# A macaron block of routed experts and linear attention on one core: routed down projection in split half precision, and the sums of two norms as accumulating ScalarE passes

**Trace summary.** The page is one execution under the profiler, slowest core; times in us unless marked ns, Lnnn a source line. Parts: engine busy times, 40 slices in busy tenths (PEclk is TensorE's granted clock), DMA queues, the critical chain, the costliest instruction groups (busy, mean ns, idle before and its releaser), DMA issues.

```text
span 1279.5 us, 23262 instructions
## 1 busy us (share of the span) xinstructions
PE 991.1 (77%) x7488; PEld 696.8 (54%) x7488; DVE 788.2 (62%) x2485; ACT 412.1 (32%) x737; POOL 695.5 (54%) x684
## 2 busy tenths in 40 slices
PE   2767986889957876989867899778787997877560
PEld 1434663565835544657755576456465675656450
DVE  5855554979655875875247697554587885324233
ACT  5332441445313532423213354112233533212110
POOL 2766445764156885274256334754667455355555
PEclk9888988999979887999878899888988999878875
DMA  8668689673266632337777535764876346679974
GB/s 241 203 182 165 131 217 201 141 177 105 66 150 140 152 99 87 79 103 188 170 166 179 132 83 106 175 188 134 208 154 164 94 92 185 163 184 246 225 194 139
DMA packets 337989, 198.58 MB, mean 155 GB/s; under 512 B 251728, under 2 KB 319952, under 8 KB 337872
## 3 DMA queue, kind: packets, MB, share of 16 engines
q1 hardware_dynamic: 312432, 129.84, 41.8%
q0 software_dynamic: 24576, 67.14, 20.6%
q10 hardware_dynamic: 864, 0.12, 0.1%
HBM read 47.05 MB, written 92.27 MB: 109 GB/s over the span
## 4 chain that ended last, share of the span: by engine, by line
PE 51%; issue 18%; DVE 11%; another core or an unknown queue 7%; POOL 6%; DMA 3%; ACT 2%; SPq 1%; ACTq 0%; POOLq 0%; DVEq 0%
PE ps L1029 11%; PE ps L962 10%; PE ps L922 5%; PE ps L924 5%; PE ps L926 5%; PE ps L1063 3%; PE ps L895 2%; PE ps L893 2%; PE ps L894 2%; POOL xsB L835 2%; DVE acc L1254 2%; PE ps L954 1%; POOL y_got L852 1%; PE ps L958 1%
## 5 line engine op out<-in xcount | busy, mean ns | idle before, releaser
L922 PE MATMUL ps<-xq,w_hi 128*128 128x128 f16 x1248 | 238.2, 231 | 45.2 <-issue 37.8
L926 PE MATMUL ps<-xq,w_lo 128*128 128x128 f16 x1248 | 239.1, 231 | 35.7 <-issue 35.6
L924 PE MATMUL ps<-xq,w_hi 128*128 128x128 f16 x1248 | 238.9, 231 | 29.5 <-issue 29.2
L1227 DVE SCALAR_TENSOR_TENSOR hid<-ps,hid 128x512 f32<-128x512 f32 x144 | 97.2, 678 | 220.2 <-remote 112.3
L962 PE MATMUL ps<-wd,hid 128*128 x624 | 175.1, 425 | 33.2 <-ACT y_sb L1146 11.2
L1129 ACT ACTIVATE hid<-ps 128x512 f32<-128x512 f32 x144 | 85.1, 591 | 328.1 <-remote 185.2
L852 POOL DMA_INDIRECT y_got<-ysB,y_pos x128 | 124.9, 975 | 99.3 <-DVE acc L1254 50.4
L835 POOL DMA_INDIRECT xsB<-rows,pos x128 | 131.6, 1028 | 79.3 <-DVE pos L1384 43.1
L835 POOL DMA_INDIRECT xsA<-rows,pos x128 | 132.1, 1032 | 74.2 <-DVE pos L1384 38.8
L1254 DVE SCALAR_TENSOR_TENSOR acc<-y_got,share,acc 128x256 f32<-128x256 f32 x256 | 127.8, 507 | 58.3 <-DMA y_got<-ysB,y_pos 31.2
L962 PEld LDWEIGHTS ps<-wd,hid 128*128 128x128 f32 x624 | 128.0, 213 | 65.4 <-issue 47.2
(11 more groups left out here) (138 smaller groups left out, 1804.4 us busy)
## 6 DMA issues: line engine op xcount, KB each, us to landing
ysA<-y_sb SPq DMA_DIRECT2D x36, 512.0 KB
ysB<-y_sb SPq DMA_DIRECT2D x36, 512.0 KB
acc<-in_x_dram SPq DMA_DIRECT2D x16, 512.0 KB
out_dram<-acc SPq DMA_DIRECT2D x16, 512.0 KB
xsA<-zeros SPq DMA_DIRECT2D x36, 128.0 KB
xsB<-zeros SPq DMA_DIRECT2D x36, 128.0 KB
acc<-in_w_chunks_dram SPq DMA_DIRECT2D x10, 256.0 KB, 4.7
xq<-xsA SPq DMA_TRANSPOSE x156
```

What stands on the lines that cost most here:

```text
L922: nc.tensor.matmul(half, w_hi[2 * k + b][:, cols], hi, start=(j == 0 and k == 0), stop=False, skip_group_check=True)
L924: nc.tensor.matmul(half, w_hi[2 * k + b][:, cols], lo, start=False, stop=False, skip_group_check=True)
L926: mm = nc.tensor.matmul(half, w_lo[2 * k + b][:, cols], hi, start=False, stop=(j == many - 1 and k == KC - 1), skip_group_check=True)
L1227: v.scalar_tensor_tensor(out=hid[:, i % N_HID, some], in0=ps[:, bank_of("gate_up", key, 1), some], scalar=W_UNSCALE, in1=hid[:, i % N_HID, ...
```

**Timings so far.**

| what | us |
|---|---|
| timed runs | 1128.15, 1133.9, 1135.17; median 1133.9 |
| span of the profiled execution | 1279.5 |
| PE busy in it | 991.1 |
| DVE busy | 788.2 |
| POOL busy | 695.5 |
| ACT busy | 412.1 |
| granted TensorE clock, mean | 0.891 |

**Computes.**

```python
x = x + 0.5 * ffn(layernorm(x))     # "A"
x = x + attn(layernorm(x))          # linear attention with decay
x = x + 0.5 * ffn(layernorm(x))     # "B", the same weights
# ffn: a shared SwiGLU (hidden 256) for all tokens, and 8 experts (hidden 128)
scores = sigmoid(x @ gate_weight.T)
topk_w, topk_idx = top_k(scores, 2)           # normed to sum one, times 2.5
hmid = silu(x @ w_gate[e].T) * (x @ w_up[e].T)
y = hmid @ w_down[e].T                        # only for the two chosen experts
out = sum_k topk_w[k] * y[topk_idx[k]] + shared_out
```

**Change tried.** Four things. The routed `down` works as the shared one does: the hidden values of every chunk are split by `hidden_hi` and `hidden_lo`, the routed down weights are kept as two half precision halves (made at the start from a staging area in acc), and each block takes three products in place of the one in float32. The ring of hid has 3 buffers in place of 4 and is given back by `hidden_lo`; the ring of split halves has 3 in place of 2 and serves all chunks. The sums of the first and third norm move from DVE (`stats`) to ACT (`sums`): four passes with an accumulated sum, one small instruction, four passes of squared distance from the mean, one small instruction; they write their main output into norm32, so `sums` waits where `norm` did. The planner gets other lengths and lags, and all its parameters and offsets are new (rows of PACE to G_LAG below; the offsets of LATER went from within 80 us to within 935 us, T_LATER from within 22 to within 1063, A_LATER from within 29 to within 953, B_LATER from within 75 to within 641, G_LATER from within 26 to within 591). With EB_GAP below zero the quads of a group in B have falling due times, and two places that took quad 0 for the first of a group now look the first up.

```diff
-N_ROWS, N_XT, N_XQ, N_Y, N_HID, N_SPLIT = 3, 2, 4, 3, 4, 2
+N_ROWS, N_XT, N_XQ, N_Y, N_HID, N_SPLIT = 3, 2, 4, 3, 3, 3
...
-    PACE = 32.3
-    FIRST_A = 6.9
-    FIRST_T = 111.2
-    A_LEAD = 243.5
-    A_GAP = 25.5
-    E_LEAD = 33.4
-    B_LAG = 73.4
-    EB_LAG = 59.1
-    E_GAP = 6.2
-    EB_GAP = 8.4
-    G_LAG = 84.0
+    PACE = 24.7
+    FIRST_A = 38.4
+    FIRST_T = -117.6
+    A_LEAD = 164.4
+    A_GAP = -45.2
+    E_LEAD = 196.3
+    B_LAG = 33.7
+    EB_LAG = 105.9
+    E_GAP = 20.2
+    EB_GAP = -0.8
+    G_LAG = 159.0
...
-        add("act", "w_hi", (i, 0), 1.8, at, [("w_hi", (last_split, 0)), ("load_w", (i - 1,)) if i > 1 else None])
-        add("dve", "w_lo", (i, 0), 2.2, at, [("w_hi", (i, 0)), ("w_lo", (last_split, 0))])
+        add("act", "w_hi", (i, 0), 1.8 if i == 1 else 2.9, at, [("w_hi", (last_split, 0)), ("load_w", (i - 1,)) if i > 1 else None])
+        add("dve", "w_lo", (i, 0), 2.2 if i == 1 else 3.4, at, [("w_hi", (i, 0)), ("w_lo", (last_split, 0))])
+        if n != "2":
+            add("act", "sums", (n, s), 4.2, at, after + [("rstd", (n, s - 1)) if s else None],
+                not_before=at - 5 if n == "1" and group_of("A", s) >= 2 else 0.0)
+            add("pool", "rstd", (n, s), 1.62, at + 2, [("sums", (n, s)), ("norm", (n, s - 1)) if s else None])
+            return
-        add("pool", "rstd", (n, s), 1.4, at + 2, [("stats", (n, s)), ("norm", (n, s - 1)) if s else None])
+        add("pool", "rstd", (n, s), 1.62, at + 2, [("stats", (n, s)), ("norm", (n, s - 1)) if s else None])
-        add("pool", "route_exp", (f, s), 1.7, at + 21, [("top2", (f, s))])
+        add("pool", "route_exp", (f, s), 1.95, at + 21, [("top2", (f, s))])
-            add("pool", "scatter", (f, s, j), 2.3, at + 26, [("places", (f, s))], lag=2.5)
+            add("pool", "scatter", (f, s, j), 2.6, at + 26, [("places", (f, s))], lag=2.5)
-        if what == "S":
-            add("act", "hidden_hi", key, 0.63, at + 3, [("gated", key)])
-            add("dve", "hidden_lo", key, 0.72, at + 4, [("hidden_hi", key)])
-            add("pe", "down", key, 1.47, at + 5, [("hidden_lo", key)])
-        else:
-            add("pe", "down", key, 0.48 * blocks_of(f, a, b), at + 4, [("gated", key)])
+        add("act", "hidden_hi", key, 0.63, at + 3, [("gated", key)])
+        add("dve", "hidden_lo", key, 0.72, at + 4, [("hidden_hi", key)])
+        add("pe", "down", key, 1.47 if what == "S" else 0.33 * blocks_of(f, a, b), at + 5, [("hidden_lo", key)])
-                [("tails", (f, g)), ("table_out", (f, g))] + scattered, lag=1.8)
+                [("tails", (f, g)), ("table_out", (f, g))] + scattered, lag=2.2)
-            add("act", "evac", key, 1.1, at + gap * q + 8, [("down", key)])
+            add("act", "evac", key, 1.0, at + gap * q + 8, [("down", key)])
-            add("pool", "gather", (f, s, h), 2.4, at + h,
-                [("y_store", (f, g, QUADS[f, g] - 1)), ("y_places", (f, g))], lag=2.0)
+            add("pool", "gather", (f, s, h), 2.53, at + h,
+                [("y_store", (f, g, q)) for q in range(QUADS[f, g])] + [("y_places", (f, g))], lag=3.2)
...
-        if name == "norm" and key[0] != "2":
+        if name == "sums":
-            gone(("norm", ("1" if key[0] == "A" else "3", key[1])), "norm", 0)
+            gone(("sums", ("1" if key[0] == "A" else "3", key[1])), "norm", 0)
-        elif name == "hidden_lo" or name == "down" and key[0] == "E":
+        elif name == "hidden_lo":
-        wd = sb("wd", [P, 2, NE * P])
+        wd_hi = sb("wd_hi", [P, 2, NE * P], F16)
+        wd_lo = sb("wd_lo", [P, 2, NE * P], F16)
-        w_stage = acc[:, NSEQ // 2:, :, :].rearrange("p s j c -> p (s j c)")[:, 0:NCH * GU]\
-            .rearrange("p (c u n) -> p c u n", c=NCH, u=4)
+        second_half = acc[:, NSEQ // 2:, :, :].rearrange("p s j c -> p (s j c)")
+        w_stage = second_half[:, 0:NCH * GU].rearrange("p (c u n) -> p c u n", c=NCH, u=4)
+        wd_stage = second_half[:, NCH * GU:NCH * GU + NE * C].rearrange("p (h n) -> p h n", h=2)
...
-            pool.wait_ge(const_set, 7)
+            pool.wait_ge(const_set, 8)
-                pool.wait_ge(var_done[n], 2 * k)
+                pool.wait_ge(var_done[n], 2 * k if n == "2" else k)
-                n_quads = quad_no[f, g_no, QUADS[f, g_no] - 1] + 1
+                n_quads = last_quad[f, g_no] + 1
...
-                if what == "S":
-                    pe.wait_ge(hi_done, shared_no[key] + 1)
-                    pe.wait_ge(lo_done, shared_no[key] + 1)
-                else:
-                    pe.wait_ge(gated_done, i + 1)
-                if what == "E" and which[1] == 0:
-                    for part in (1, 2):
-                        pe.wait_ge(wd_in[part], 16 * (SPLITS[part][1] - SPLITS[part][0]))
+                pe.wait_ge(hi_done, i + 1)
+                pe.wait_ge(lo_done, i + 1)
-                b = i % N_HID
-                many = NT if what == "S" else blocks_of(f, *which)
+                n, many = i % N_SPLIT, NT if what == "S" else blocks_of(f, *which)
-                        n, cols = shared_no[key] % N_SPLIT, slice(which[1] * P, (which[1] + 1) * P)
-                        nc.tensor.matmul(half, hid_h[:, n, tok], ws_hi[:, :, cols], start=(first and j % 2 == 0),
-                                         stop=False, skip_group_check=True)
-                        nc.tensor.matmul(half, hid_l[:, n, tok], ws_hi[:, :, cols], start=False, stop=False,
-                                         skip_group_check=True)
-                        mm = nc.tensor.matmul(half, hid_h[:, n, tok], ws_lo[:, :, cols], start=False,
-                                              stop=(last and j % 2 == 1), skip_group_check=True)
+                        cols, w, w_rest = slice(which[1] * P, (which[1] + 1) * P), ws_hi, ws_lo
-                        cols = bass.ds(expert_cols[key][j], P)
-                        mm = nc.tensor.matmul(half, hid[:, b, tok], wd[:, :, cols], start=(j % 2 == 0),
-                                              stop=(j % 2 == 1 or j == many - 1), skip_group_check=True)
+                        cols, w, w_rest = bass.ds(expert_cols[key][j], P), wd_hi, wd_lo
+                    nc.tensor.matmul(half, hid_h[:, n, tok], w[:, :, cols], start=(first and j % 2 == 0),
+                                     stop=False, skip_group_check=True)
+                    nc.tensor.matmul(half, hid_l[:, n, tok], w[:, :, cols], start=False, stop=False,
+                                     skip_group_check=True)
+                    mm = nc.tensor.matmul(half, hid_h[:, n, tok], w_rest[:, :, cols], start=False,
+                                          stop=(last and (j % 2 == 1 or j == many - 1)), skip_group_check=True)
...
+                    if i > 1:
+                        act.wait_ge(wd_in[i - 1], 16 * (last - first))
+                        ins = nc.scalar.activation(wd_hi[:, :, first * P:last * P], wd_stage[:, :, first * P:last * P],
+                                                   ACT.Copy, scale=W_SCALE)
-                    old = chunks[i - N_HID]
-                    if old[0] == "S":
-                        act.wait_ge(lo_done, shared_no[old] + 1)
-                    else:
-                        act.wait_ge(down_done, i + 1 - N_HID)
+                    act.wait_ge(lo_done, i + 1 - N_HID)
-                i, n = chunk_no[key], shared_no[key]
+                i, some = chunk_no[key], slice(0, slots_of(*key))
-                if n >= N_SPLIT:
-                    act.wait_ge(down_done, chunk_no[shared[n - N_SPLIT]] + 1)
-                nc.scalar.copy(hid_h[:, n % N_SPLIT, :], hid[:, i % N_HID, :]).then_inc(hi_done, 1)
+                if i >= N_SPLIT:
+                    act.wait_ge(down_done, i + 1 - N_SPLIT)
+                nc.scalar.copy(hid_h[:, i % N_SPLIT, some], hid[:, i % N_HID, some]).then_inc(hi_done, 1)
-                    nc.scalar.copy(y_sb[:, n % N_Y, 2 * b:2 * b + many, :].rearrange("p j c -> p (j c)"),
-                                   ps[:, bank_of("down", key, b), 0:many * C]).then_inc(evac_done, 1)
+                    nc.scalar.activation(y_sb[:, n % N_Y, 2 * b:2 * b + many, :].rearrange("p j c -> p (j c)"),
+                                         ps[:, bank_of("down", key, b), 0:many * C], ACT.Copy, scale=W_UNSCALE)\
+                        .then_inc(evac_done, 1)
+
+            def sums(n, s):
+                if n == "1":
+                    act.wait_ge(x_in[s % 4], 16 * (s // 4 + 1))
+                else:
+                    act.wait_ge(out_resid_done, val("out_resid", s, per=NT))
+                if s > 0:
+                    act.wait_ge(rstd_done[n], s)
+                if row_no["A" if n == "1" else "B", s] > 0:
+                    act.wait_ge(row_lo_done, row_no["A" if n == "1" else "B", s])
+                for j in range(NT):
+                    ins = nc.scalar.activation(norm32[:, j, :], acc[:, s, j, :], ACT.Copy,
```

(31 more changed lines are left out.)

50 lines of the change are left out of this document (28 added, 22 removed).

**Effect.** Change in run time: -1.3%.

The changed kernel takes 1117.53 us (median of 4 runs, 1109.64 to 1119.44) against 1131.66 us (4 runs) of the kernel before: a ratio of 0.9865, with a 95% interval from 0.9821 to 0.9909. It is faster, by 14 us (1.35%, clear of noise but small) where 44 had been forecast. It lies inside the stated range of 1045 to 1140, but the gain is a third of the forecast's.

A forecast was written before the change was run, and what follows sets the result against it. PE was taken as nearest to a bound, with the bound changing between stretches. From 1133.9 us, terms -25, +8, -1, +6, +2.5 and -35 gave 1089.4, say 1090 us; range 1045 to 1140.

The forecast's parts named there:

- What bounds the kernel: Whole kernel: PE nearest to a bound, busy 77% and 51% of the chain, with the bound changing between stretches.
- Routed down on PE, -25 us: Routed down: three half precision products per block save 36 us of PE at mean clock; 70% reaches the end.
- hidden_hi and hidden_lo, +8: Routed chunks, between gated and down: the added splits make PE wait, +8 us, bounds 0 and +14 with cover.
- 9 predicted: DVE: statistics leave, hidden_lo and weight halves come; 9 us less work, -1 us at the end.
- Sums on ACT, +6 and +2.5: First and third norm: ACT rises to about 611 us, costing +6 us (0 to +20), and +2.5 in the head.
- The new order, -35: Planner's order: a guessed third of PE's 124 us of waits goes, -35 us, bounds -85 and +50.
- The argument from truer lengths of scatters and gathers: Planner lengths: the old order did not know of 41 us of POOL time over 128 pairs each.
- -9.5 us for the tasks: All terms except the new order: -25, +8, -1, +6 and +2.5 us.
- second rival: Planner's order gives nothing, leaving -9.5 us: 1124 us, chance 0.16; its sign is PE's waits as long as before.
- The third: ACT's list: sums ahead of silu or hidden_hi holds PE up; slower, 1177 us, chance 0.12.
- The fourth: ACT: Square needs another function table than silu, two loads per set; 1125 us, chance 0.03.
- the saving of 43 us: Routed down: a skill page's spacing, estimated as 98 ns per product, would save 43 us instead of 32; not adopted.

The follow-up runs named there:

- before_again: The kernel before, without an edit, profiled a second time: 1129.68 us, profiled span 1127.9 us.
- s1: Changed kernel in its own order, two of three half precision products left out of each routed down block: 1113.93 us.
- s4: Kernel before in its own order, routed down computed for 128 of its 256 output channels: 1125.58 us.
- s3: Changed kernel, routed rows fetched by plain copies instead of transposes, and two of three products left out of each routed down block: 1062.89 us.
- e3: Both task changes (routed down, sums) on the kernel before, with its old offsets, parameters and lengths of other tasks: 1193.41 us, ratio 1.0532.
- s5: Changed kernel with the accumulating passes of sums over 64 of the 256 channels: 1111.77 us.

**Why the prediction was right or wrong.**

**What bounds the kernel: wrong.** The prediction took the 112 us of issue gaps as the profile's own, which before_again bears out, and then still used shares of the chain from that same profile, and its clock. In a clean profile PE had 20% of the chain, not 51%, and SPq and POOL together 36%.

**Routed down on PE, -25 us: the failed step.** The size of the work was right: 33.7 us less PE busy against 36 predicted, a product at 0.110 us. (32 us at full clock are 34 at the 0.936 of the clean profile; the 36 came from the 0.891 of the disturbed one. The 51% of it are 18 us, not the 16 that the prediction gives.) The part of it that was to reach the end, 70%, taken between PE's share of the chain and its busy share, was wrong. In a fixed order it is 5% (s1) or 8% (s4), and even without the transposes 5 to 8% (s3). With the order fitted to the tasks again it may come back: 1.9% is 21 us, close to the predicted 25, but with an error of about 11, and for the down projection with or without the sums.

**hidden_hi and hidden_lo, +8: too much.** PE waited for hidden_lo for 5.2 us in all, against 19.6 for the shared chunks alone in the clean profile of before. The rate of the shared chunks did not carry over: PE waited in 4 of 144 chunks. It depends on the order, though: under the old plan (e3) PE waited 22.7 us for hidden_lo and 3.7 for hidden_hi. DVE is 15.0 us less busy (802.0 to 787.0; 9 predicted).

**Sums on ACT, +6 and +2.5: the work about right, its effect open.** ACT went from 410.5 to 584.5 us, where 611 was predicted. The set on the timeline of ACT (start, length, instruction):

```profile
406.42 0.42 ACT L1161 ACTIVATE norm<-acc 128x256 f32<-128x256 f32 x1 [2.56 <-DVE acc L1512]
406.74 0.19 ACT L1161 ACTIVATION_READ_ACCUMULATOR norm<-acc 128x1 f32 x1
406.84 0.40 ACT L1161 ACTIVATE norm<-acc 128x256 f32<-128x256 f32 x1
...
408.39 0.51 ACT L1168 ACTIVATE norm<-acc,less_mean 128x256 f32<-128x256 f32 x1
...
410.50 0.30 ACT L1172 ACTIVATE var_eps<-sum_sq,eps 128x4 f32<-128x4 f32 x1
410.71 0.60 ACT L1138 CAST hid_h<-hid 128x512 f16<-128x512 f32 x1
```

It runs from 406.42 to 410.71, 4.3 us against 4.6. A pass without bias or scale pointer takes 0.40 us, one with a bias 0.49, and each has an instruction behind it that reads the accumulator. What it costs the end is open: s5 puts some 6 us on about a quarter of this work, without being clear of noise, while the searched orders show no loss by the sums (0.980 with them, 0.979 without). The +2.5 us in the head did not come. The first set starts at 5.46 us on ACT, where the statistics of the kernel before started at 8.42 on DVE, behind an instruction that waited for another DMA; PE's first product is at 22.39 us, and was at 23.19 in the clean profile of before.

**The new order, -35: this was no estimate.** The chosen value was a third of PE's waits, and PE's idle time grew by 20 us instead. Most of the forecast's 44 us was this term. The argument from truer lengths of scatters and gathers is not borne out: the old tasks with the true lengths and a new search average 0.998 of before. What an order is worth is seen only against other orders. Under the old plan the same tasks take 76 us more than the changed kernel (e3), and the changed kernel's own order is 9 us above the mean of the three others found for the same tasks (1108.9).

**Both halves together.** The sum had -9.5 us for the tasks and -35 for the order. Told apart in the same way by e3, the tasks under the old plan are about +60 and the new plan about -75. Both were far off and nearly cancel; that 1117.53 fell between 1045 and 1140 was luck. PE's idle time rose by 20.0 us, which is what the prediction had named as the sign of its second rival.

**The rivals.** None was right as told. The second (nothing from the order, 1124) is nearest by number. The third, sums ahead of silu, did not show: PE waited 1.9 us for silu, once, while silu waited for PE for 59.1 and 46.8 us. The fourth is excluded by the single table load; here the profile has Square, Copy, Identity and Silu in one set, which the page "ScalarE: Activation LUTs" of the Trainium skill, Table sets, left open. The spacing of products stayed at 0.110 us in the routed down too, so the saving of 43 us, the estimate by the sustained figures of "TensorE: Matmul & The Clock Gate" in the Trainium skill, Back-to-back issue gap, did not come: 33.7 us came off.

**What stays open.** How much of the 14 us belongs to the tasks and how much to the luck of this order; three orders for each set do not settle it. What in the planner's model is off by 34 to 68 us was not tried, nor what the 60 us of e3 are made of. Why the saving does not come through is shown only as far as that neither the transposes nor the lower clock account for most of it.

**What to carry to other kernels.**

When the profiled execution is far longer than the timed ones, profile it again before reading shares or chains from it. In a kernel with several engines busy for 50 to 80% of the span and fixed lists, a busy share is no price: in this one PE was busy for 80%, and almost none of its saving came through in the fixed order. Price a saving by deleting the work in that order first (69 us of PE gave 4), and then compare whole sets of orders, since one order against another is worth as much as the change. Here the order with the lowest planned sum was also the fastest. And a plan must be made anew for changed tasks; the old one cost 5%.
